# Routing weights of a mixture-of-experts layer made on GpSimd instead of VectorE

**Profile.** One profiled execution on the slowest core, in us unless ns is written; L12 is line 12 of the kernel. 1 busy time (PEld: TensorE's weight loads), 2 busy tenths in 40 slices (PEclk: granted clock), 3 DMA queues, 4 the chain that ended last, 5 costly groups with the idle time before them and its releaser, 6 DMA issues.

```text
span 623.6 us, 28754 instructions
## 1 busy us (share of the span) xinstructions
PE 558.8 (90%) x11801; PEld 449.6 (72%) x11801; DVE 468.2 (75%) x1147; ACT 386.4 (62%) x805; POOL 259.8 (42%) x365
## 2 busy tenths in 40 slices
PE   4899999899999988999999899887799999999990
PEld 2677767667666766676667666665699999999980
DVE  5888888788878799888998989899565673433552
ACT  2766667566656675658676555643666666676650
POOL 5111111111211144445365564737257777744551
PEclk9999999999999999999999999998999999999996
DMA  6323222201000101010010010110132123432445
GB/s 160 98 87 100 72 73 70 84 19 34 21 7 29 37 4 33 29 49 31 6 59 26 28 38 15 38 33 29 50 82 80 57 87 87 112 95 79 131 141 172
DMA packets 45215, 38.64 MB, mean 62 GB/s; under 512 B 11504, under 2 KB 37808, under 8 KB 45088
## 3 DMA queue, kind: packets, MB, share of 16 engines
q1 hardware_dynamic: 36688, 23.96, 13.4%
q0 software_dynamic: 4320, 8.92, 4.4%
q10 hardware_dynamic: 4080, 3.93, 2.1%
HBM read 18.75 MB, written 12.01 MB: 49 GB/s over the span
## 4 chain that ended last, share of the span: by engine, by line
PE 60%; DVE 22%; issue 6%; POOL 5%; ACT 3%; DMA 3%; SPq 0%; POOLq 0%; DVEq 0%; ACTq 0%
PE ps_s L834 13%; PE ring L1231 8%; PE ring L1185 7%; DVE rmax L1444 7%; PE ring L842 6%; DVE shifted L1448 6%; PE ps_s L1219 5%; PE ring L1247 5%; PE ring L1072 3%; PE ps_s L1200 2%; PE ring L1164 2%; PE ring L1078 2%; DVE stats L1468 2%; POOL moved_dram L1676 2%; PE ring L1160 2%
## 5 line engine op out<-in xcount | busy, mean ns | idle before, releaser
L1278 ACT ACTIVATE probsT<-ring 128x512 f32<-128x512 f32 x192 | 104.5, 594 | 112.8 <-PE ring L1231 111.9
L1444 DVE TENSOR_REDUCE rmax<-ps_s 128x16 f32<-128x1024 f32 x96 | 117.1, 1220 | 15.8 <-PE ps_s L1219 14.6
L1448 DVE TENSOR_TENSOR shifted<-ps_s,rmax 128x1024 f32<-128x1024 f32 x96 | 117.6, 1225 | 10.2 <-PE ring L1072 0.5
L1231 PEld LDWEIGHTS ring<-const,shifted 128*128 128x128 f32 x768 | 83.7, 142 | 42.4 <-issue 40.6
L1231 PE MATMUL ring<-const,shifted 128*128 128x128 f32 x768 | 106.9, 282 | 4.5 <-DVE room L1563 2.1
L931 DVE TENSOR_TENSOR room<-room,ps_s 128x384 f32<-128x384 f32 x71 | 39.3, 554 | 75.6 <-PE ring L842 57.0
L1247 PEld LDWEIGHTS ring<-vbd,probsT 128*32 128x32 f32 x6144 | 63.1, 110 | 42.3 <-issue 25.6
L798 POOL DMA_INDIRECT y_dram<-room x71 | 70.2, 988 | 53.0 <-DVE room L936 40.2
L834 PE MATMUL ps_s<-room 128*128 128x128 f32 x648 | 81.5, 276 | 1.4 <-issue 0.7
L1247 PE MATMUL ring<-vbd,probsT 128*32 128x18 f32 x6144 | 72.3, 187 | 8.4 <-issue 5.9
L834 PEld LDWEIGHTS ps_s<-room 128*128 128x128 f32 x648 | 76.7, 192 | 2.2 <-issue 1.4
(11 more groups left out here) (199 smaller groups left out, 912.9 us busy)
## 6 DMA issues: line engine op xcount, KB each, us to landing
room<-kS SPq DMA_DIRECT2D x92, 64.0 KB
room<-moved_dram SPq DMA_DIRECT2D x71, 65.0 KB, 1.9
room<-y_dram ACTq DMA_DIRECT2D x10, 256.0 KB, 3.1
room<-in_x SPq DMA_DIRECT2D x8, 256.0 KB, 4.2
cin<-in_ctx SPq DMA_DIRECT2D x8, 192.0 KB, 2.8
w_exp<-in_L_ffn_wg SPq DMA_DIRECT2D x8, 192.0 KB, 3.0
w_exp<-in_L_ffn_wu SPq DMA_DIRECT2D x8, 192.0 KB, 3.1
w_exp<-in_L_ffn_wd SPq DMA_DIRECT2D x8, 192.0 KB, 3.5
```

The lines of the kernel that those rows point to most:

```text
L1231: last = nc.tensor.transpose(ring[u.bank][:, k * P:(k + 1) * P], flat[:, c:c + P], ident)
L1278: nc.scalar.activation(probsT[p % 2][:, 4 * g:4 * g + 4, :], ring[u.bank][:].rearrange("p (k c) -> p k c", c=P), ACT.Exp, scale=SCALE)\
L1444: V.reduce_max(rmax[p % 2][:].rearrange("p (g k) -> p g k", g=GROUPS), ps_s, AX.X).then_inc(rmax_ready, 1)
L1448: V.tensor_tensor(shifted[p % 2][:].rearrange("p (g k) s -> p g k s", g=GROUPS), ps_s, rmax[p % 2][:].rearrange("p (g k) -> p g k", g=GROU ...
```

**Timings so far.**

| | before |
|---|---|
| median of 3 runs | 630.58 us (626.79 to 631.89) |
| the profiled execution | 625.43 us |
| span of its profile | 623.6 us |
| TensorE (PE) busy | 558.8 us, 90% |
| VectorE (DVE) busy | 468.2 us, 75% |
| ScalarE (ACT) busy | 386.4 us, 62% |
| GpSimd (POOL) busy | 259.8 us, 42% |
| chain that ended last | PE 60%, DVE 22%, issue 6%, POOL 5%, ACT 3%, DMA 3% |

**Computes.**

```python
logits = xf @ w_router
probs = jax.nn.softmax(logits, axis=-1)
topw, topi = jax.lax.top_k(probs, TOP_K)              # TOP_K = 2
topw = topw / jnp.sum(topw, axis=-1, keepdims=True)
combine = jnp.sum(jax.nn.one_hot(topi, NUM_EXPERTS, dtype=xf.dtype) * topw[..., None], axis=1)
g = jax.nn.silu(jnp.einsum('td,xdh->txh', xf, wg))
u = jnp.einsum('td,xdh->txh', xf, wu)
eo = jnp.einsum('txh,xhd->txd', g * u, wd)
out = jnp.einsum('txd,tx->td', eo, combine)
```

**Patch.** GpSimd's step `w1` takes over five operations of VectorE: the gap, the sum 1+w, its reciprocal (now a power of -1), the product, and the copy of the row numbers. VectorE signals after the two largest logits (`top_ready`) in place of after the gap. The moves wait on `weight_ready` besides `rows_known`. `step` issues one GpSimd operation that first waits for the one before it.

```diff
     def choose_dve(dve, n):
         dve.wait_ge(ring_drained[u.bank], u.drained())
+        wait(dve, weight_ready, t)
         for s in range(SUB):
             last = V.max(out=top[:, s, :], in_=logits[:, s, :])
-        in_turn(dve, last)
-        wait(dve, weight_ready, t)
-        V.tensor_tensor(gap[:], top[:, :, 1], top[:, :, 0], ALU.subtract).then_inc(gap_ready, 1)
+        last.then_inc(top_ready, 1)
+        dve.wait_ge(top_ready, t + 1)
...
     def place_dve(dve, n):
...
-        V.tensor_copy(pos_i[r][:], pos_f[:])
-        rows = const[:, C_ROW:C_ROW + 2 * SUBS].rearrange("p (k s) -> p k s", k=2)[:, :, t * SUB:(t + 1) * SUB]
-        V.tensor_copy(moved[r][:].bitcast(I32)[:, :, :, E], rows)
-        dve.wait_ge(weight_ready, t + 1)
-        in_turn(dve, V.tensor_scalar(wsum[:], w1st[:], 1.0, None, ALU.add))
-        in_turn(dve, V.reciprocal(moved[r][:, 0, :, E + 1], wsum[:]))
-        V.tensor_tensor(moved[r][:, 1, :, E + 1], w1st[:], moved[r][:, 0, :, E + 1], ALU.mult).then_inc(rows_known, 1)
+        V.tensor_copy(pos_i[r][:], pos_f[:]).then_inc(rows_known, 1)
...
             elif name == "w1":
-                wait(pool, rows_known, t)
-                pool.wait_ge(gap_ready, t + 1)
-                G.tensor_tensor(w1st[:], base_e, gap[:], ALU.pow).then_inc(weight_ready, 1)
+                b = BUFFER_OF[t]
+                pool.wait_ge(top_ready, t + 1)
+                step(gap[:], top[:, :, 1], top[:, :, 0], ALU.subtract)
+                step(w1st[:], base_e, gap[:], ALU.pow)
+                step(wsum[:], w1st[:], one, ALU.add)
+                step(moved[b][:, 0, :, E + 1], wsum[:], minus_one, ALU.pow)
+                wait(pool, rows_moved[b], MOVED * EARLIER[t])
+                rows = const[:, C_ROW:C_ROW + 2 * SUBS].rearrange("p (k s) -> p k s", k=2)[:, :, t * SUB:(t + 1) * SUB]
+                G.tensor_copy(moved[b][:].bitcast(I32)[:, :, :, E], rows)
+                step(moved[b][:, 1, :, E + 1], w1st[:], moved[b][:, 0, :, E + 1], ALU.mult, weight_ready)
             elif name in MOVES:
                 b, (s, k) = BUFFER_OF[t], divmod(MOVES.index(name), 2)
                 pool.wait_ge(rows_known, t + 1)
+                pool.wait_ge(weight_ready, t + 1)
                 pool.wait_ge(doubled, t + 1)
```

More of the change, by code:

```diff
@@ L390, in _build @@
     w_exp = sb("w_exp", [P, EXPERTS, W_ALL])
-    small = sb("small", [P, 20])
+    small = sb("small", [P, 28])
     fres = [sb(f"fres{r}", [P, SUB, E]) for r in range(4)]
@@ L520, in _build @@
     sel_ready = sem("sel_ready")
-    gap_ready = sem("gap_ready")
+    top_ready = sem("top_ready")
     weight_ready = sem("weight_ready")
@@ L1595, in _ @@
         G = nc.gpsimd
-        eps5, eps6, neg_half, zero, base_e = [small[:, SUB * k:SUB * k + SUB] for k in range(5)]
+        eps5, eps6, neg_half, zero, base_e, one, minus_one = [small[:, SUB * k:SUB * k + SUB] for k in range(7)]
+        G.memset(one, 1.0)
+        G.memset(minus_one, -1.0)
         G.memset(eps5, 1e-5)
```

**Outcome.** The edit cost 1.0% of the run time.

The changed kernel takes 636.18 us (median of 6 runs, 633.31 to 642.64) against 629.79 us before (median of 6 runs, 626.79 to 631.89). The ratio is 1.0102 with a 95% interval of 1.0061 to 1.0144: about 6.4 us slower. The profiled execution took 633.31 us, its span is 631.5 us, 7.9 us above the span of before.

The account below looks back on a forecast made before the run. It took the TensorE-VectorE chain to bound the attention loop, and TensorE the expert loop, with GpSimd's scatters deciding up to about 517 us. From 630.6 us, 5.3 us more stand less 2.5 us gain gave 633.4; predicted 633, range 627 to 638.

Parts of the forecast that it names:

- The gain in the attention loop: Attention loop, five of eight tiles: work leaving VectorE returns at most about 5 us, counted as 2.5 us.
- The strongest way to the other side: VectorE paces the attention loop: all 5 us return, hand-over costs 3 us, 628.5 us, or 624; over 1% faster had 0.10.
- No gain on VectorE in the expert loop: Expert loop, three later tiles: removing VectorE's operations returns nothing, as VectorE has room beside the expert matmuls.
- The growth of the stand: Expert loop: TensorE's wait for moved rows grows about 5.3 us, 4.3 from tiles 6 and 7, about 1 from tile 5.
- the term for one tile: GpSimd's added work per tile, operations and hand-overs together: an estimate of 2.15 us.
- the second power: Added operation on GpSimd in each tile's weights, priced at 1.04 us.
- The hand-over to the move: GpSimd's added operations: priced with some 0.07 us of hand-over each, within the per-tile estimate.
- Nothing behind it wins the loss back: After TensorE's stand in the expert loop: the growth of about 5.3 us stays in the total time.
- Tile 5 as a slip of about 1 us in the queue: Expert loop, GpSimd: tile 5 sits before a 1.4 us wait, so its added work adds only about 1 us.
- The sum: Whole kernel: 630.6 + 5.3 - 2.5 = 633.4 us, predicted as 633 us.
- The prediction's likeliest case: Whole kernel: time within 1% of before, chance 0.71, against 0.19 for slower and 0.10 for faster by over 1%.

**Why the prediction was right, and where it was short.**

**The outcome and its cause.** The kernel became 6.4 us slower (ratio 1.0102, interval 1.0061 to 1.0144) because the routing of the last three tiles runs in the expert loop at a time when GpSimd issues scatters back to back, and TensorE cannot form block 33, the first that needs rows of these tiles, before the last of their moves has landed. The longer weights there moved the last move from 515.91 to 522.37 us, and TensorE's stand (its idle time ahead of block 33) grew from 1.34 to 7.35 us. Three measurements carry this: with the change on these three tiles alone the kernel took 639.22 us (ratio 1.0121, interval 1.0055 to 1.0187); with the change on the other five alone it took 628.11 us (ratio 0.9945, interval 0.9909 to 0.9981); and with the change on all tiles, but scatters of expert blocks thinned out while the moves run, it took 629.29 us, level with the kernel before (ratio 0.9992, interval 0.9951 to 1.0033), the stand then 1.73 us. The kernel before, thinned in the same way, took 628.54 us, so the thinning by itself does not explain the recovery.

**The gain in the attention loop: forecast 2.5 us of at most 5, and it came in about that size.** The profile has the loop 2.18 us shorter; the run with these five tiles alone gives 0.55% of 630.74 us, 3.5 us, with an interval from 1.2 to 5.7 us. The strongest way to the other side had all 5 us coming back there. The middle of the interval speaks against it, its upper end does not rule it out.

**No gain on VectorE in the expert loop: nothing contradicts it.** With the change on the late tiles alone there was no gain that offset the loss.

**The growth of the stand: forecast 5.3 us, measured 6.0 us, in part by chance.** The mechanism was right, the term for one tile was too small: 2.15 us forecast, 2.7 us measured from the scatter ahead of the weights to the move behind them, at both tiles 6 and 7. The operations were priced well (0.20 us each, 1.01 us for the second power). The hand-over to the move was not: GpSimd's queue now waits for the last product before it goes on, and the gap ahead of the move grew from 0.20 to 0.91 us. The kernel before already had such a gap, behind the norm factors of the last tile, for which GpSimd waits in the same way:

```profile
465.19 1.03 POOL L798 DMA_INDIRECT y_dram<-room  x1 [0.80 <-POOL rstd L1609]
```

Counted from the first transposition of the expert loop in each kernel, the last move went out 8.6 us later than before (after 78.9 in place of 70.2 us): 2.7 us each from tiles 6 and 7, 1.5 us from tile 5, 1.3 us from slower blocks ahead of tile 5's weights, 0.4 us in one longer scatter. The stand grew by less because TensorE itself came to it 2.3 us later, and because block 33 followed the last move 0.3 us sooner (5.19 in place of 5.52 us). The forecast had neither the larger delay nor this offset.

**Nothing behind it wins the loss back: true, but more was lost there.** The prediction had the stand as the end of the cost. After 7.35 us of idle the granted clock was at its lower level, the first gate and up matmuls took 2.74 us in place of 1.50 us, and the stretch from block 33 to the last matmul group grew by 1.35 us. In the run with only the late tiles changed the same matmuls took 2.77 us after a stand of 7.25 us; with the scatters thinned, 1.51 us after 1.73 us.

**Tile 5 as a slip of about 1 us in the queue: too little, and not the only cost.** From the scatter ahead of its weights to the first move behind them it was 11.54 us before and is 13.06 us after, 1.5 us more. Its longer weights also stand ahead of the last tile's norm factors; ScalarE waited 0.98 us for those, and TensorE 1.07 us (0.68 and 0.39) for ScalarE, in place of 0.17 us. The prediction did not look at what else queues behind the weights on GpSimd.

**The sum** of 633.4 us was 2.8 us below the measured 636.18 us, inside the range of 627 to 638 us. It started from 630.6 us, where six runs of the kernel before have a median of 629.79 us, so the forecast change of 2.8 us stands against a measured 6.4 us. The prediction's likeliest case was a change within 1%; the measured 1.02% lies just outside, with an interval that reaches to both sides of that limit. The two profiles are 7.9 us apart, 5.1 us more than forecast: 0.7 us in the stand, 1.35 us behind it, 0.9 us at ScalarE, 1.4 us between the first blocks of the expert loop, 0.4 us at the end and 0.3 us of gain that did not come. The 1.4 us go with a granted clock of 0.81 in 443 to 452 us. The other three kernels with the change in it, in part or whole, show 0.81 or 0.82 at their first blocks too, and the kernel before, with and without the thinning, 1.00. But the kernel with only the late tiles changed has no changed step ahead of its first blocks. With one profile of each, what causes that dip stays open: it is neither put down to the change nor ruled out as a part of its cost.

**What to carry to other kernels.**

An engine that is 42% busy over the whole span can still be full where it matters: ask of each stretch which engine's queue the next stage waits for, and price moved work there, with its hand-over, at full cost. If the same step runs in several stretches, it can pay to move it in one and not in the other; here the change on the five tiles in the attention loop gained 0.55% and the change on the three in the expert loop lost 1.21%. A stand of TensorE can also cost what the clock loses behind it (here matmuls of 2.74 us in place of 1.50 us after 7.35 us of idle), and everything queued in program order behind the longer step comes later too.

**What the runs showed of the hardware.**

A VectorE operation that reads two SBUF tiles can be held up by a GpSimd operation that does the same, and it is then charged for the wait. In the kernel after, GpSimd's sum of 512 columns and VectorE's product end together, and the product takes 1.11 us where its median is 0.216 us. GpSimd's and VectorE's timelines:

```profile
469.21 1.29 POOL L1657 TENSOR_TENSOR room<-hres,room 128x512 f32<-128x512 f32 x1
```

```profile
469.48 1.11 DVE L605 TENSOR_TENSOR at_expert<-chosen,rank 128x64 f32<-128x64 f32 x1
470.63 0.22 DVE L607 TENSOR_REDUCE pos_f<-at_expert 128x8 f32<-128x64 f32 x1
```

The Trainium skill, page "GPSIMD Engine Reference", section "8. Key points", has the two engines share their SBUF interfaces, with contention for VectorE instructions in a 2-port mode or with two SBUF inputs; this trace agrees for two inputs, by these numbers. In the kernel before it was the gap that was caught once, at 1.06 us against a median of 0.166 us, beside another 1.26 us sum of GpSimd; in the kernel after, one of the two comparisons that now come at that point was caught (1.09 us against a median of 0.191 us). Operations with one input were caught too: in the kernel before, VectorE's copy of the place numbers took 1.13 us against a median of 0.172 us beside a 1.27 us sum of GpSimd. So a mean of a group can hold a wait that stays when the operation goes. VectorE's busy time fell by 4.0 us where the five groups of before add up to 7.8 us; the groups of the comparison and of the product grew by 1.0 and 0.8 us (2.3 to 3.3 and 1.8 to 2.6 us), and the rest of the difference is not traced here.

The same section has VectorE about twice as fast for elementwise work; on tiles of 128x4 here it depends on the operation: 0.20 us against 0.16 us for a sum, but 1.01 us for GpSimd's power against 0.18 us for VectorE's reciprocal.
